# Eight-core block kernel: z clipped out of PSUM, corrections in three GpSimd steps, level 5 in full-width moves, and a new order and bank map for every engine

### What is the reference?

```python
q = _short_conv(h @ wq, conv_q)   # 4 taps along the tokens, then silu; k and v likewise
g = -exp(A_log) * softplus(h @ f_a @ f_b + dt_bias)
beta = sigmoid(h @ b_w)
def step(St, inp):                # one token, one head, St is 128x128
    St = St * exp(gt)[..., None]
    err = kt . St
    St = St + bt * kt (vt - err)
    ot = qt . St
og = o * sigmoid(gate); og = og * rsqrt(mean(og * og) + EPS)
x = x + (og * onorm_w) @ wo
```

### Which lines change?

It (1) drops ScalarE's copy `zp` of the z projection: VectorE adds the bias and clips straight from the PSUM bank, and later takes the maximum from the same bank, which so stays held from `projz` of a tile to its `smax`; (2) computes the corrections for the next group's convolution on GpSimd in three instructions instead of five, over all sliding windows at once, with zeros behind the last three tokens; (3) reads level 5 in one instruction over 128 partitions where two over 32 partitions each stood (`take_level` on VectorE, `take_z_product` on ScalarE); (4) orders the instructions of all five engines anew and assigns every product to another bank. Many events move with the order; the multiplications of a tile on TensorE are the same in number and shape.

```diff
-            BK = {"G": 1, "K0": 3, "K1": 0, ..., "pd": 1, "pk": 5, "pkt": 3, "pq": 0, "pss": 5, "pv": 1, "pvt": 4, "pz": 3}
+            BK = {"G": (0, 0), "K0": (3, 3), "K1": (2, 2), ..., "pd": (4, 4), "pk": (0, 0), "pkt": (4, 4), "pq": (3, 3),
+                  "pss": (2, 2), "pv": (1, 1), "pvt": (3, 3), "pz": (5, 5)}
+            def bk(name, t):
+                return bank[BK[name][t % 2]]
...
 # ScalarE
-                    def take_z(t):
-                        eng.activation(zp[:, :], bank[BK["pz"]][:, :], ACT.Identity,
-                                       bias=HP[:, head(t), 3 * KS:HPN]).then_inc(ev["zp"], 1)
...
-                            for h in range(2):
-                                rw = quarter(2 * h + 1)
-                                x_ = eng.activation(Zm[5][rw, :, :], ps[rw, :, :], ACT.Copy)
+                            x_ = eng.activation(Zm[5][:, :, :], ps[:, :, :], ACT.Copy)
...
 # GpSimd, next_corrections
-                        eng.tensor_tensor(nx, hnew[:, l_:, :], w_[:, :, 0:1].to_broadcast([P, 3 - l_, 3]), ALU.mult)
-                        eng.tensor_tensor(ctmp[:, l_:, 0:2], hnew[:, l_:, 1:3], w_[:, :, 1:2].to_broadcast([P, 3 - l_, 2]), ALU.mult)
-                        eng.tensor_tensor(ctmp[:, l_:, 2:3], hnew[:, l_:, 2:3], w_[:, :, 2:3], ALU.mult).then_inc(ev["c0"], 1)
+                        h_ = hnew[:, l_:, :]
+                        windows = bass.AP(h_.tensor, h_.offset, [list(h_.ap[0]), [6, 3 - l_], [1, 3], [1, 3]])
+                        eng.tensor_tensor(prod[:, l_:, :, :], windows, w_.unsqueeze(2).to_broadcast([P, 3 - l_, 3, 3]), ALU.mult).then_inc(ev["c0"], 1)
                         after(eng, "c0", t)
-                        eng.tensor_tensor(nx[:, :, 0:2], nx[:, :, 0:2], ctmp[:, l_:, 0:2], ALU.add).then_inc(ev["c1"], 1)
+                        eng.tensor_tensor(nx, prod[:, l_:, :, 0], prod[:, l_:, :, 1], ALU.add).then_inc(ev["c1"], 1)
                         after(eng, "c1", t)
-                        eng.tensor_tensor(nx[:, :, 0:1], nx[:, :, 0:1], ctmp[:, l_:, 2:3], ALU.add).then_inc(ev["corr"], 1)
+                        eng.tensor_tensor(nx, nx, prod[:, l_:, :, 2], ALU.add).then_inc(ev["corr"], 1)
...
 # VectorE
                     def clip_z(t):
-                        eng.tensor_scalar(zc[:, :], zp[:, :], SOFTPLUS_MAX, None, ALU.min).then_inc(ev["zc"], 1)
+                        eng.tensor_scalar(zc[:, :], bk("pz", t)[:, :], HP[:, head(t), 3 * KS:HPN], SOFTPLUS_MAX,
+                                          ALU.add, ALU.min).then_inc(ev["zc"], 1)
                     def softplus_max(t):
-                        eng.tensor_tensor(r[:, :], r[:, :], zp[:, :], ALU.max).then_inc(ev["smax"], 1)
+                        eng.scalar_tensor_tensor(r[:, :], bk("pz", t)[:, :], HP[:, head(t), 3 * KS:HPN], r[:, :],
+                                                 ALU.add, ALU.max).then_inc(ev["smax"], 1)
...
-                            for h in range(2):
-                                rw = quarter(2 * h)
-                                x_ = eng.tensor_tensor(Am[5][rw, :, :], ps[rw, 0, :, :], nd_[rw].to_broadcast([QUART, C, QUART]), ALU.mult)
+                            x_ = eng.tensor_tensor(Am[5][:, :, :], ps[:, 0, :, :], nd_.to_broadcast([P, C, QUART]), ALU.mult)
```

More of the change, by code:

```diff
@@ L345, in packed @@
             def packed(i, s):
-                return bank[i][:, 0:C * QUART // 2].rearrange("p (n m) -> p n m", m=1 << s)
+                return i[:, 0:C * QUART // 2].rearrange("p (n m) -> p n m", m=1 << s)
             ev = {}
@@ L483, in key_sums @@
                             for q4 in range(4):
-                                mm = eng.matmul(bank[BK["pss"]][quarter(q4), c:c + 1], ksq[:, c * P + q4 * QUART:c * P + (q4 + 1) * QUART],
+                                mm = eng.matmul(bk("pss", t)[quarter(q4), c:c + 1], ksq[:, c * P + q4 * QUART:c * P + (q4 + 1) * QUART],
                                                 ones[:, 0:1], start=True, stop=True)
@@ L496, in diagonal @@
                                 at = slice(c * P + q4 * QUART, c * P + (q4 + 1) * QUART)
-                                mm = eng.matmul(bank[BK["pd"]][quarter(q4), c * QUART:(c + 1) * QUART], kraw[t % 2][:, at],
+                                mm = eng.matmul(bk("pd", t)[quarter(q4), c * QUART:(c + 1) * QUART], kraw[t % 2][:, at],
                                                 qraw[:, at], start=True, stop=True)
-                        mm.then_inc(ev["diag"], 1)
+                        mm
                     def level(s, t):
@@ L503, in level @@
                         if s == LEVELS - 1:
-                            ps = bank[BK["L6"]][:, :].rearrange("p (f c n) -> p f c n", f=2, c=C)
+                            ps = bk("L6", t)[:, :].rearrange("p (f c n) -> p f c n", f=2, c=C)
                             for c in range(C):
@@ L526, in z_product @@
                         if s == LEVELS - 1:
-                            ps = bank[BK["Z6"]][:, 0:C * HALF].rearrange("p (c n) -> p c n", c=C)
+                            ps = bk("Z6", t)[:, 0:C * HALF].rearrange("p (c n) -> p c n", c=C)
                             for c in range(C):
@@ L530, in z_product @@
                         elif s == LEVELS - 2:
-                            ps = bank[BK["Z5"]][:, 0:C * QUART].rearrange("p (c n) -> p c n", c=C)
+                            ps = bk("Z5", t)[:, 0:C * QUART].rearrange("p (c n) -> p c n", c=C)
                             for c in range(C):
@@ L546, in y_product @@
                         if s == LEVELS - 1:
-                            ps = bank[BK["Y6"]][:, 0:C * HALF].rearrange("p (c n) -> p c n", c=C)
+                            ps = bk("Y6", t)[:, 0:C * HALF].rearrange("p (c n) -> p c n", c=C)
                             for c in range(C):
@@ L550, in y_product @@
                         elif s == LEVELS - 2:
-                            ps = bank[BK["Y5"]][:, 0:C * QUART].rearrange("p (c n) -> p c n", c=C)
+                            ps = bk("Y5", t)[:, 0:C * QUART].rearrange("p (c n) -> p c n", c=C)
                             for c in range(C):
@@ L628, in step @@
                             level(2, i + 2)
+                        if on(i + 2):
+                            after(eng, "zc1", i + 2)
+                            y_product(1, i + 2)
                         if on(i + 1):
+                            after(eng, "gq6", i + 1)
+                            errors(0, i + 1)
+                        if on(i + 4):
+                            after(eng, "vt3", i + 3)
+                            after(eng, "y6c", i + 1)
+                            project(2, i + 4)
+                        if on(i + 1):
+                            after(eng, "y6c", i + 1)
                             after(eng, "rc0", i + 1)
-                            after(eng, "y6c", i + 1)
                             solve(0, i + 1)
[L633 to L636, removed]
+                        if on(i + 2):
+                            after(eng, "gq2", i + 2)
+                            after(eng, "gk2", i + 2)
+                            level(3, i + 2)
+                        if on(i + 2):
+                            after(eng, "lev2", i + 2)
+                            z_product(2, i + 2)
                         if on(i + 1):
                             after(eng, "uc0", i + 1)
+                            after(eng, "qev2", i + 2)
                             state(0, i + 1)
@@ L751, in step @@
                         if on(i + 2):
                             after(eng, "zc5", i + 2)
+                            after(eng, "gout", i + 1)
                             y_product(5, i + 2)
+                        if on(i + 3):
+                            after(eng, "kln", i + 3)
+                            after(eng, "qkk", i + 3)
+                            after(eng, "uc3", i + 1)
+                            after(eng, "qkq", i + 3)
+                            level(0, i + 3)
+                        if on(i + 4): project(1, i + 4)
@@ L754, in step @@
                         if full(i + 1):
+                            after(eng, "ktc", i + 2)
                             after(eng, "zqa", i + 1)
                             out_sums(i + 1)
+                        if on(i + 3):
+                            after(eng, "kb0", i + 3)
+                            after(eng, "gq0", i + 3)
+                            after(eng, "kodd", i + 3)
+                            level(1, i + 3)
+                        if on(i + 2):
+                            after(eng, "y5pc", i + 2)
+                            z_product(6, i + 2)
@@ L758, in _ @@
+                        if on(i + 3):
+                            after(eng, "y5c", i + 2)
+                            turn_values(i + 3)
+                        if on(i + 3):
+                            after(eng, "zln", i + 1)
+                            after(eng, "lev1", i + 3)
```

(119 more changed lines are left out.)

580 lines of the change are left out of this document (206 added, 374 removed), and 9 rows, old and new, of the table BK.

### What did one profiled run look like?

The page is one execution under the profiler, slowest core; times in us unless marked ns, Lnnn a source line. Parts: engine busy times, 40 slices in busy tenths (PEclk is TensorE's granted clock), DMA queues, the critical chain, the costliest instruction groups (busy, mean ns, idle before and its releaser), DMA issues. The chain is left out here.

```text
span 3362.2 us, 169656 instructions; the slowest of 8 cores (3325.3 to 3362.2 us)
## 1 busy us (share of the span) xinstructions
PE 3037.0 (90%) x75456; PEld 2140.8 (64%) x75456; DVE 2499.6 (74%) x6165; ACT 2133.9 (63%) x4939; POOL 1788.7 (53%) x3161
## 2 busy tenths in 40 slices
PE   4499999999999999999999999999999999999747
PEld 3266666676667666666676766666666666666523
DVE  1287778887778887787787878787888888878441
ACT  2276667776667776676676766666777766667411
POOL 0165556665566665565565655555666655556300
PEclk7598889998889998898898989898999999999878
DMA  1100000000000000000000000000100000000020
GB/s 49 19 20 18 18 18 20 21 20 18 18 18 21 19 20 18 18 24 24 21 26 24 26 24 23 24 25 23 30 27 27 28 26 26 26 24 19 6 81 6
DMA packets 140917, 79.17 MB, mean 24 GB/s; under 512 B 27536, under 2 KB 138640, under 8 KB 140192
## 3 DMA queue, kind: packets, MB, share of 16 engines
q1 hardware_dynamic: 139632, 66.16, 7.1%
q0 software_dynamic: 560, 2.16, 0.2%
HBM read 67.76 MB, written 0.52 MB: 20 GB/s over the span
## 5 line engine op out<-in xcount | busy, mean ns | idle before, releaser
L1056 POOL TENSOR_TENSOR KB<-KB,tot 128x256 f32<-128x256 f32 x768 | 520.7, 678 | 893.0 <-PE bank L520 591.9
L467 PE MATMUL bank<-hn,w_qkv 128*128 128x512 f32 (+1 forms) x1280 | 647.6, 631 | 4.5 <-ACT lnk L809 2.6
L1154 DVE SCALAR_TENSOR_TENSOR acc<-bank,HP,acc 128x511 f32<-128x511 f32 (+2 forms) x864 | 637.1, 737 | 13.6 <-ACT hnew L775 3.2
L1207 DVE TENSOR_TENSOR QKF<-QKF,tot 128x256 f32<-128x256 f32 (+1 forms) x768 | 601.4, 783 | 3.9
L467 PEld LDWEIGHTS bank<-hn,w_qkv 128*128 128x128 f32 x1280 | 243.1, 216 | 178.7 <-issue 167.9
L768 ACT ACT_TABLE_LOAD x261 | 334.9, 1283 | 26.1 <-DMA HP<-in_L_attn_dt_bias_dram 21.5
L868 ACT ACTIVATE U<-bank,nD 128x128 f32<-128x128 f32 x512 | 188.1, 367 | 227.2 <-PE bank L576 226.9
L564 PE MATMUL bank<-invT,Zm 32*32 32x16 f32 x16384 | 250.9, 184 | 67.7 <-issue 66.3
L1192 DVE TENSOR_TENSOR Am<-bank,DM 128x64 f32<-128x64 f32 x640 | 141.8, 222 | 214.6 <-PE bank L520 199.8
L564 PEld LDWEIGHTS bank<-invT,Zm 32*32 32x32 f32 x16384 | 193.3, 111 | 152.5 <-issue 109.4
L1222 DVE SCALAR_TENSOR_TENSOR R<-vT,rn,bank 128x128 f32<-128x128 f32 x512 | 169.8, 332 | 154.9 <-PE bank L572 151.4
(11 more groups left out here) (212 smaller groups left out, 6571.6 us busy)
## 6 DMA issues: line engine op xcount, KB each, us to landing
w_qkv<-in_L_attn_wv_dram SPq DMA_DIRECT2D x128, 128.0 KB, 2.2
w_qkv<-in_L_attn_wk_dram SPq DMA_DIRECT2D x128, 128.0 KB, 2.2
w_fb<-in_L_attn_f_b_dram SPq DMA_DIRECT2D x128, 64.0 KB, 1.9
w_qkv<-in_L_attn_wq_dram SPq DMA_DIRECT2D x64, 128.0 KB, 2.2
w_o<-in_L_attn_wo_dram SPq DMA_DIRECT2D x32, 128.0 KB, 2.1
w_s<-in_L_attn_w_dram SPq DMA_DIRECT2D x3, 1024.0 KB, 7.1
xs<-in_L_attn_x_dram POOLq DMA_DIRECT2D x1, 2048.0 KB, 16.4
w_gb<-in_L_attn_g_b_dram SPq DMA_DIRECT2D x32, 64.0 KB, 2.3
```

Of the source, the lines that this page charges most:

```text
L467: mm = eng.matmul(bank[BK["p" + "qkv"[n_]]][:, first:], w_qkv[t % 2][:, n_, k, :], hn[:, k, tok], start=(k == 0), stop=(k == KD - 1))
L1056: eng.tensor_tensor(e_, e_, t_.to_broadcast([P, GROUP // (2 * m), m]), ALU.mult).then_inc(ev[f"gk{s}"], 1)
L1154: tell(eng.scalar_tensor_tensor(dst, bank[BK["p" + x_]][:, 0:GROUP - sh], w_, dst, ALU.mult, ALU.add), f"{x_}t{j}")
L1207: tell(eng.tensor_tensor(o_, o_, t_.unsqueeze(1).to_broadcast([P, nf, GROUP // (2 * m), m]), ALU.mult), f"gq{s}")
```

### What were the times without the change?

| | us |
|---|---|
| median of 3 runs | 3379.02 (3361.37 to 3497.36) |
| the profiled execution's own time | 3364.34 |
| its span (slowest core, core 6) | 3362.2 |
| span of the other cores | 3325.3 to 3350.0 |
| TensorE busy | 3037.0 (90%) |
| VectorE busy | 2499.6 (74%) |
| ScalarE busy | 2133.9 (63%) |
| GpSimd busy | 1788.7 (53%) |
| mean granted TensorE clock, core 6 | 0.901 |

### Faster or slower?

The kernel now needs 4.0% more time.

| | before | after |
|---|---|---|
| median, us | 3377.13 (10 runs) | 3498.49 (10 runs) |
| profiled execution / its span, us | 3364.34 / 3362.2 | 3498.32 / 3496.2 |
| TensorE busy, us | 3037.0 | 3181.3 |
| VectorE, ScalarE, GpSimd busy, us | 2499.6, 2133.9, 1788.7 | 2490.0, 2061.3, 1661.8 |
| mean granted clock, all cores | 0.901 to 0.919 | 0.858 to 0.878 |

The kernel became slower: the ratio of after to before is 1.0397, 95% interval 1.0369 to 1.0425, or 134 us, which is also the difference of the two profiled executions. Four of the ten runs of before were in a slower state with a lower granted clock on one die; they count in its median and not in the ratio, so the two medians lie only 121 us apart. Every engine but TensorE has less to do than before. TensorE has the same 75,456 instructions, yet is busy 144 us longer.

The account below looks back on a forecast made before the run. TensorE was taken to bound the loop, busy 756.57 of 800 us. With the clock unchanged, 38 us of returned idle time made 3379 - 38 = 3341, say 3345 us, range 3275 to 3425 us.

Parts of the forecast that it names:

- The clock stays near 0.91: TensorE's granted clock in the loop: no change from 0.91, so 1.2 GHz for some 18% of the time.
- idle term: TensorE's gaps: the new order returns a quarter of 1.2 us idle a tile, 38 us of 150 over 128 tiles.
- low-clock stretches follow idle ones: TensorE's clock in the loop: fewer gaps give back both idle and low-clock time; the clock was put at no change.
- TensorE bounds the loop: Loop between 1000 and 1800 us: TensorE is busy 756.57 of 800 us, idle 1.2 us of a 21.6 us tile.
- The idle time in sight: TensorE's gaps: two short causes, 0.47 us; dependent small products placed farther apart were to reduce the idle time.
- The new operations: VectorE, ScalarE and GpSimd: their changed work is not on the path, with 4 to 9 us of slack a tile.
- The clip from PSUM: VectorE: clip costs about 0.69 us against 0.42 from SBUF; with one level 5 instruction fewer, VectorE stays about level.
- The strongest way to the other side: Step's end, z bank held: one 0.8 us wait a tile adds 100 us, 3480 us; slower by over 2% had 0.18.

### Why the prediction missed

**The main cause.** The forecast was 3345 us, 1% faster; the kernel took 3498, 4% slower (1.0397), which is 134 us. Of a core's 128 tiles 96 only carry the state ("state-only tiles"), and the loss is mainly there. The new order has TensorE run small products alone, of 1 to 128 columns, for 8.2 us in such a tile at full clock, where the longest stretch without a 512-column matmul was 6.7 us. When TensorE also falls idle for a few tenths of a microsecond there, its clock falls to 1.2 GHz and stays low through the k projection. So 7.53 us of a state-only tile are at 1.2 GHz where 3.96 were, and TensorE is busy 1.37 us longer in it for the same products: 131 us in 96 tiles. Less idle time gives 36 us back, which leaves 95 of the 134 us.

It is shown by one useless 128x512 matmul in each of these tiles. In the middle of the stretch of small products it brings the changed kernel to 3385 us (1.0055); issued behind the k projection it brings it to 3579 us (1.0569). It is shown from the other side by the kernel before: with its z projection moved beside its v projection, and no other change, it takes 3624 us (1.0752), and 9.41 us of a state-only tile are at 1.2 GHz.

**The step that failed: "The clock stays near 0.91".** The sum had a term for idle time and none for the clock. Its idle term came about: a quarter of TensorE's idle time, 0.3 us a tile, was to be returned, and over the state-only tiles of all cores it fell from 1.26 to 0.88 us. (In the 32 full tiles it rose, from 0.92 to 1.41 us.) The clock, put at no change, went from 0.91 to 0.82 between 1000 and 1800 us, the stretch from which the sum was taken, and cost 131 us.

The argument was that low-clock stretches follow idle ones, so that fewer gaps give back both. Its first half holds: of the 500 falls of the clock that were counted in state-only tiles after the change, 445 had more than 0.15 us of idle time in the 3 us before, 0.63 us in the median. The second half does not, for it left out what runs around a gap. In 489 of the 500 no 512-column matmul had run in those 3 us. With less idle time, but longer among small products, the time at 1.2 GHz almost doubled.

The kernel before had hinted at it. In one of its tiles the v projection took 1.88 us at 2.4 GHz and the k projection 3.45 us at 1.2 GHz, and a gap of 0.47 us stands 1.1 us ahead of the fall of the clock between the two (TensorE's busy share is the second number, the granted clock the third from the end):

```profile
1513.00:1514.00 1.00, 0.55 (x23) 0.35 (x21) 0.69 (x3) 0.27 (x2) 0.61 (x1) 1.00 0.00 0
...
1515.00:1516.00 1.00, 0.93 (x20) 0.83 (x8) 0.97 (x4) 0.22 (x1) 0.94 (x1) 0.55 0.08 16
```

A gap of nearly the same length (0.43 us) precedes the fall in the tile read after the change. The question to ask was where the large products lie. Before, at full clock, the z, v and k projections stood apart, at 0, 4.5 and 13.1 us of a 19.5 us tile. After, z, k and v stand at 0, 9.3 and 14.8 us of 19.2.

The Trainium skill ("TensorE: Matmul & The Clock Gate", Part 1) says that the low clock is the default and activity releases it. The trace agrees: the clock is 0.50 or 1.00 but in the microseconds in which it changes, and all 500 rises after the change had a 512-column matmul in the 3 us before. The advice of the Trainium skill in the same page's section "Why this matters for your kernels" is to avoid idle gaps between bursts of matmuls. The trace agrees in kind, but here far less than a pause between bursts was enough: no gap in the 3 us before a fall was longer than 1.63 us, and in 55 of the 500 falls TensorE had been idle for 0.15 us or less, so a nearly fully busy engine can lose the clock too.

**TensorE bounds the loop: right.** After the change it is busy 758 of the 800 us from 1000 to 1800 as well.

**The idle time in sight was read too narrowly.** The prediction took it for short causes that a wider spacing of dependent products would shorten. In 800 us of the kernel before, only 7.5 of TensorE's 43 idle us were waits for another engine; 30 us were ended by no engine that the profile shows (`issue`), in gaps of up to 2.3 us, the largest group being this:

```profile
PE bank L564 <- issue: 20.0, 17, 2.3
```

After, waits for another engine are 1.0 us and the others 38 us in the same stretch. That the forecast saving came about in size is therefore in part luck; what causes these gaps stays open.

**The new operations (clip of z from PSUM, corrections, level 5) lie off the path: half right.** In busy time they do. The clip from PSUM was put at 0.69 us and took 0.751, the maximum went from 0.678 to 0.732, and level 5 from two moves of 0.281 to one of 0.285 us, so VectorE stayed level, as said. These are the rows after, 1000 to 1800 us (busy, mean ns | idle before):

```profile
L1162 DVE TENSOR_SCALAR zc<-bank,HP 128x512 f32<-128x512 f32 x34 | 25.5, 751 | 8.5 <-PE bank L476 8.5
L1169 DVE SCALAR_TENSOR_TENSOR r<-bank,HP,r 128x512 f32<-128x512 f32 x34 | 24.9, 732 | 0.0
L1189 DVE TENSOR_TENSOR Am<-bank,nD 128x128 f32<-128x128 f32 x34 | 9.7, 285 | 3.2 <-PE bank L516 3.2
```

But latency counts even with slack: the new order with the old operations put back took 3620 us (1.0754). Thus the operations are worth about 120 us in this order. With them a state-only tile has 2.5 us less at 1.2 GHz, and waits of TensorE for the state (0.28 us a tile) are gone. Which of the three brings it was not tried, and part may lie in where the copy of z was put.

**The strongest way to the other side, one wait of 0.8 us a tile behind VectorE's queue, 3480 us: near in time by luck.** It had the sign and nearly the time (3498), but not the cause. No wait for the held z bank shows. Two waits that come to 1.02 us together do appear, 0.43 us for the gated output and 0.59 us for the queries, but only in the 32 full tiles, where the loss is 27 us in all, and there the kernel before had 0.43 us of such waits. Issuing level 0 ahead of the last y product there, and starting the queries ahead of the output's gating, cut the waits to 0.44 us and a full tile at full clock from 27.73 to 27.28 us.

### What carries over to other kernels?

Where the granted clock is below 1.00 in a busy stretch, lay the step out by time and mark the large matmuls and the gaps: the spacing of the large ones is part of the schedule, as much as the waits are, and an order that is shorter at full clock (19.17 us against 19.50 a tile) can lose 4%. Over four of these kernels the time at 1.2 GHz in a state-only tile follows the longest stretch without a 512-column matmul in a tile at full clock: 4.4 us (the extra matmul in the middle) goes with 2.66 us, 6.7 (before) with 3.96, 8.2 (after) with 7.53, and 9.7 (before, z moved beside v; only 15 such tiles) with 9.41. A matmul without use, put in the middle of a stretch of small ones, tests this in one run, but it needs its twin beside a large product to rule out everything else. When a large product is moved, look at what its time had covered: the moved v projection exposed 60 us of waits in 800.

### What did the runs show of the hardware?

TensorE's clock can fall while the engine is busy for most of the time, if what it issues are products of 1 to 128 columns: the median fall after the change had 0.63 us of idle time in the 3 us before it, and 55 of 500 had 0.15 us or less. One more 512-column matmul among them raised the mean clock of a stretch from 0.82 to 0.94. Over the state-only tiles, each microsecond at 1.2 GHz went with 0.46 us of added tile time after and 0.61 us before (straight lines fitted to the tiles), so small products lose less at the low clock than projections, which take about twice as long. A z product of 32 small matmuls (the first line: at 2.4 GHz it took 0.44 us) took 0.62 us at 1.2 GHz; a projection took 1.88 us at 2.4 GHz, and the slowest k projection 3.78 us at 1.2 GHz:

```profile
1534.88 0.62 PE L544 MATMUL bank<-inv,Am 32*32 32x16 f32 x32
...
1542.73 3.78 PE L470 MATMUL bank<-hn,w_qkv 128*128 128x512 f32 x4
```

A third level of the clock shows too, neither 1.2 nor 2.4 GHz. In the run with the extra matmul in the middle, the granted clock of cores 4 and 5 was 0.81 for 58 us between 920 and 1019 us, on both cores at the same time; in the profiled executions of before and after it does not occur.

On GpSimd, five correction steps took 1.50 us a tile and three take 0.62 us: 0.64 us of the old went to the first, which wrote 6 elements of a partition (644 ns), against 224 ns for the product over all windows, of 18 elements. Size does not explain this; what does was not tried.

```profile
L1022 POOL TENSOR_TENSOR CT<-hnew,HP 128x6 f32<-128x6 f32 (+1 forms) x36 | 23.2, 644 | 0.0
```
```profile
L1016 POOL TENSOR_TENSOR prod<-hnew,HP 128x18 f32<-128x18 f32 (+1 forms) x34 | 7.6, 224 | 0.0
```
